# Layer norms of a two-block transformer kernel taken apart: per quarter of the input, and per sequence inside the first attention's loop

**Profiler page.** One profiled execution on the slowest core, in us unless ns is written; L12 is line 12 of the kernel. 1 busy time (PEld: TensorE's weight loads), 2 busy tenths in 40 slices (PEclk: granted clock), 3 DMA queues, 4 the chain that ended last, 5 costly groups with the idle time before them and its releaser, 6 DMA issues.

```text
span 3670.7 us, 111952 instructions
## 1 busy us (share of the span) xinstructions
PE 3393.0 (92%) x43110; PEld 2185.3 (60%) x43110; DVE 2973.0 (81%) x3085; ACT 2103.3 (57%) x3325; POOL 2427.3 (66%) x2565
## 2 busy tenths in 40 slices
PE   6999937999999999999999999999999999999984
PEld 4666615666656666666666666666656666666653
DVE  4555577889888898888888888988888888989875
ACT  3555525666656566566666565665656665656652
POOL 0000027878787788787787787887777887878761
PEclk7999958999999999999999999999999999999997
DMA  2000000111121111111111111112111111111111
GB/s 68 1 0 0 1 0 23 34 33 32 41 51 38 30 29 33 52 44 37 33 32 35 47 41 33 32 32 53 44 37 31 34 30 46 44 36 32 32 34 34
DMA packets 92808, 121.09 MB, mean 33 GB/s; under 512 B 24896, under 2 KB 43072, under 8 KB 92480
## 3 DMA queue, kind: packets, MB, share of 16 engines
q1 hardware_dynamic: 81680, 102.71, 11.2%
q10 hardware_dynamic: 10800, 13.87, 1.3%
HBM read 20.01 MB, written 2.10 MB: 6 GB/s over the span
## 4 chain that ended last, share of the span: by engine, by line
PE 65%; DVE 16%; issue 9%; ACT 4%; POOL 2%; SPq 2%; DMA 1%; DVEq 0%; ACTq 0%; POOLq 0%
PE quad L603 16%; PE bank L696 8%; PE bank L653 6%; PE wide L638 6%; PE quad L616 4%; PE wide L676 4%; PE bank L751 4%; PE wide L444 4%; DVE area_d L1565 3%; PE wide L678 3%; PE quad L737 3%; DVE area_d L1549 2%; DVE sumsq L1540 2%; PE bank L401 2%; PE quad L413 2%
## 5 line engine op out<-in xcount | busy, mean ns | idle before, releaser
L1293 POOL TENSOR_TENSOR area_d<-area_d 128x1024 f32<-128x1024 f32 x384 | 907.7, 2364 | 148.9 <-DVE area_d L1549 113.3
L603 PE MATMUL quad<-w_qkv_sb,shifted 128*128 128x512 f32 x1536 | 742.5, 607 | 28.5 <-ACT v_odd L1019 19.2
L1302 POOL TENSOR_TENSOR area_d<-area_d,rnorm 128x1024 f32<-128x1024 f32 x384 | 745.5, 1941 | 31.1
L653 PEld LDWEIGHTS bank<-ident_f,area_d 128*128 128x128 f32 x3072 | 362.2, 142 | 291.2 <-issue 212.4
L983 ACT ACTIVATE squares<-quad 128x1024 f32<-128x1024 f32 x384 | 393.0, 1023 | 234.5 <-PE quad L603 234.5
L1549 DVE TENSOR_TENSOR area_d<-quad,table 128x1024 f32<-128x1024 f32 x384 | 467.3, 1217 | 63.7 <-ACT squares L983 60.7
L1565 DVE TENSOR_TENSOR area_d<-quad,table 128x1024 f32<-128x1024 f32 x384 | 467.1, 1216 | 48.2 <-ACT squares L983 45.7
L653 PE MATMUL bank<-ident_f,area_d 128*128 128x128 f32 x3072 | 479.3, 279 | 17.8 <-POOL area_d L1302 11.1
L1540 DVE TENSOR_REDUCE sumsq<-squares 128x16 f32<-128x1024 f32 x384 | 460.0, 1208 | 0.0
L603 PEld LDWEIGHTS quad<-w_qkv_sb,shifted 128*128 128x128 f32 x1536 | 273.4, 194 | 256.2 <-issue 213.1
L1012 ACT ACTIVATE area_c<-bank 128x512 f32<-128x512 f32 x384 | 226.6, 590 | 344.0 <-PE bank L653 343.8
(11 more groups left out here) (129 smaller groups left out, 5649.4 us busy)
## 6 DMA issues: line engine op xcount, KB each, us to landing
band<-area_c SPq DMA_DIRECT2D x1440, 64.0 KB
w_qkv_sb<-in_w_qkv ACTq DMA_DIRECT2D x15, 512.0 KB, 3.6
w_o_sb<-in_w_o ACTq DMA_DIRECT2D x5, 512.0 KB, 5.6
resid<-in_x SPq DMA_DIRECT2D x4, 512.0 KB, 6.0
result<-resid SPq DMA_DIRECT2D x4, 512.0 KB, 3.2
w_sb<-in_w ACTq DMA_DIRECT2D x5, 341.0 KB, 3.5
w_qkv_sb<-in_w_qkv SPq DMA_DIRECT2D x3, 512.0 KB, 6.4
w_sb<-in_w ACTq DMA_DIRECT2D x5, 192.0 KB, 2.5
```

What stands on the lines that cost most here:

```text
L603: last = mm(unit_ps[u % 2][:, i * CHUNK:(i + 1) * CHUNK], shifted[odd][:, tile * P:(tile + 1) * P], w_qkv_sb[:, at:at + CHUNK], start=True ...
L653: last = mm(turn_ps[:, i * P:(i + 1) * P], rotated[:, u, at:at + P], ident_f[:, :], start=True, stop=True, is_transpose=True)
L1293: tt(rotated[:, u, :], rotated[:, u, :], by_sin[:, u % 2, :], ALU.add).then_inc(rotation_done, 1)
L1302: tt(unit, unit, rnorm[:, tile, side, :].unsqueeze(2).broadcast_to([P, HEADS, HEAD_DIM]), ALU.mult)\
```

**Old kernel.**

| what | value |
|---|---|
| time, median of 3 runs | 3673.17 us |
| the profiled execution's own time | 3672.51 us |
| its span | 3670.7 us |
| PE busy | 3393.0 us (92%) |
| DVE busy | 2973.0 us (81%) |
| ACT busy | 2103.3 us (57%) |
| POOL busy | 2427.3 us (66%) |
| 0 to 20 us: PE busy, granted clock | 3.97 us, 1.00 |
| 20 to 60 us: PE busy, granted clock | 27.24 us, 0.51 |
| 60 to 100 us: PE busy, granted clock | 38.13 us, 0.89 |
| 100 to 500 us: PE busy, DVE busy, granted clock | 350.65 us, 211.28 us, 0.95 |
| 500 to 540 us: PE busy, DVE busy, granted clock | 15.48 us, 31.50 us, 0.63 |
| 540 to 560 us: PE busy, granted clock | 13.54 us, 0.76 |

**Task.**

```python
def _layernorm(x, axis=-1): ...            # over the last axis, 128 values; no gain, no bias

def _L0_attn_ref(x, ...):                   # x: (16, 256, 128) float32; 16 heads of 8
    xd = (x @ W_down).reshape(b, t, h, s)
    keys, queries = ...einsum(xd, tokeys) * scale, ...einsum(xd, toqueries) * scale
    values = ...einsum(xd, tovalues)
    attn = softmax(einsum(queries, keys))   # all 256 x 256 of a head
    out = einsum(attn, values).reshape(b, t, e)
    return out @ W_unify + b_unify

def _L0_ffn_ref(x, ...):                    # 6 layers
    for i in range(DEPTH):
        x = attn_layer(shift_tokens(x), ...) + x     # local windows of 32, 16 heads of 64
        x = ffn_layer(shift_tokens(x), ...) + x
    return x

def reference(...):
    x = x + _layernorm(_L0_attn_ref(_layernorm(x), ...))
    x = x + _layernorm(_L0_ffn_ref(_layernorm(x), ...))
    return x
```

**Modification.** Norm 0 is computed per quarter (`ln_input`): the first quarter ahead of the attention, the other three behind the steps -1, 0 and 1 of its loop. The memsets come first, and the loads of the weights and constants are issued behind the input's first quarter and ahead of the other three. Norms 1 and 2 are computed per sequence inside the loop: a step of VectorE has, for the sequence two behind, `centre_seq`, `variance_seq`, `add_normed_seq` (residual plus norm 1), the same centring and variance of the residual, and `scale_seq`. TensorE turns the sequence three behind (`turn_normed_seq`) and ScalarE writes it to `stream`. Norms 1 and 2 between the stages, and the 32 turns there, are gone. The memset of `band` moves from VectorE to GpSimd.

```diff
+        seq_y, seq_xc, seq_sq = (area_c[:, i * TOKENS:(i + 1) * TOKENS].rearrange("p (t d) -> p t d", t=TILES)
+                                 for i in range(3))
+        seq_sum, seq_ss = sb("seq_sum", [P, TILES]), sb("seq_ss", [P, TILES])
+        seq_var, seq_rstd = sb("seq_var", [P, TILES]), sb("seq_rstd", [P, TILES])
...
         @block.sync
         def _(sp):
-            for c in range(LN_PARTS):
+            def load_x(c):
                 rows = slice(c * LN_TILES, (c + 1) * LN_TILES)
                 sp.dma_start(resid[:, rows, :], x.rearrange("(n p) d -> p n d", p=P)[:, rows, :]).then_inc(in_x[c], 16)
-            sp.dma_start(ident_f[:, :], ident).then_inc(in_const, 16)
-            sp.dma_start(mask_f[:, :], mask).then_inc(in_const, 16)
-            sp.dma_start(rope_sb[:, :, :, :], rope).then_inc(in_const, 16)
+
+            load_x(0)
             sp.dma_start(w_down_sb, w_down).then_inc(in_first, 16)
             sp.dma_start(qk_pad_sb, qk_pad).then_inc(in_first, 16)
             sp.dma_start(v_block_sb, v_block).then_inc(in_first, 16)
             sp.dma_start(w_unify_sb, w_unify).then_inc(in_first, 16)
             sp.dma_start(one_rows[:, :], ones_at).then_inc(in_first, 16)
             sp.dma_start(b_unify_sb, b_unify.partition_broadcast(P)).then_inc(in_first, 16)
+            sp.dma_start(ident_f[:, :], ident).then_inc(in_const, 16)
+            sp.dma_start(mask_f[:, :], mask).then_inc(in_const, 16)
+            sp.dma_start(rope_sb[:, :, :, :], rope).then_inc(in_const, 16)
+            for c in range(1, LN_PARTS):
+                load_x(c)
             load_scales(sp, 0)
             load_q(sp, 0)
...
+                elif place == 1:
+                    pe.wait_ge(a_y_sb, nth_of_used(n - 1, 1, 0))
                 elif place != 0:
-                    pe.wait_ge(a_y_sb, nth_of_used(n - 1, 1, 0))
+                    pe.wait_ge(stream_ready, nth(n - 2, 1, 0))
...
+            def turn_normed_seq(n, place):
+
+                pe.wait_ge(seq_scaled, nth(n, 2, 1))
+                if place != SEQS - 1:
+                    pe.wait_ge(a_y_sb, nth_of_used(n + 1, 1, 0))
+                else:
+                    pe.wait_ge(stream_ready, nth(n - 1, 1, 0))
+                for t in range(TILES):
+                    last = mm(a_o_ps[:, t * P:(t + 1) * P], seq_xc[:, t, :], ident_f[:, :], start=True, stop=True,
+                              is_transpose=True)
+                last.then_inc(seq_turned, 1)
...
                 if now:
                     a_turn_max(*this, 0)
                     a_scores(*this, 1)
+                if before3:
+                    turn_normed_seq(*oldest)
+                if now:
                     a_keys(*this, 0, 0)
                 if before:
...
-            for c in range(SEQS * TILES // 4):
-                pe.wait_ge(ln_scaled, nth(1, LN_PARTS, 4 * c // LN_TILES))
-                if c >= 2:
-                    pe.wait_ge(stream_ready, c - 1)
-                for i in range(4):
-                    last = mm(proj[c % 2][:, i * P:(i + 1) * P], ln_xc[:, 4 * c + i, :], ident_f[:, :],
-                              start=True, stop=True, is_transpose=True)
-                last.then_inc(x_turned, 1)
 
...
-            def ln_square(i):
-                for c in range(LN_PARTS):
-                    act.wait_ge(ln_centred, nth(i, LN_PARTS, c))
-                    rows = slice(c * LN_TILES, (c + 1) * LN_TILES)
-                    av(ln_sq[:, rows, :], ln_xc[:, rows, :], ACT.Square).then_inc(ln_squared, 1)
-
-            ln_square(0)
+            def ln_square(i, c):
+                act.wait_ge(ln_centred, nth(i, LN_PARTS, c))
+                rows = slice(c * LN_TILES, (c + 1) * LN_TILES)
+                av(ln_sq[:, rows, :], ln_xc[:, rows, :], ACT.Square).then_inc(ln_squared, 1)
+
+            ln_square(0, 0)
...
+            def square_seq(n, place, i):
+
+                act.wait_ge(seq_centred, nth(n, 2, i))
+                if i > 0 or place != 0:
+                    act.wait_ge(seq_ss_done, nth(n, 2, i - 1))
+                av(seq_sq[:, :, :], (seq_y if i == 0 else seq_xc)[:, :, :], ACT.Square).then_inc(seq_squared, 1)
+
+            def take_normed_seq(n, place):
+                act.wait_ge(seq_turned, nth(n, 1, 0))
+                av(stream[:, bass.ds(n, 1), 1:TOKENS + 1].rearrange("p a n -> p (a n)"), a_o_ps[:, 0:TOKENS], ACT.Copy)\
+                    .then_inc(stream_ready, 1)
...
                 if before:
                     a_exponentials(*old, 3, 1)
+                if before2:
+                    square_seq(*older, 0)
+                if before3:
+                    take_normed_seq(*oldest)
                 if now:
                     a_exponentials(*this, 0, 0)
                 if before:
...
+                if before2:
+                    square_seq(*older, 1)
+                if now:
                     a_exponentials(*this, 1, 1)
...
-            for place in (-1, 0, 1):
+            for place in range(-1, 3):
                 a_step(place, place)
-            with nc.Fori(2, SEQS - 1, engines=[act.engine], hint_back_edge=True) as seq:
+                if place + 2 < LN_PARTS:
+                    ln_square(0, place + 2)
+            with nc.Fori(3, SEQS - 1, engines=[act.engine], hint_back_edge=True) as seq:
                 a_step(seq)
-            for place in (SEQS - 1, SEQS):
+            for place in range(SEQS - 1, SEQS + 3):
                 a_step(place, place)
-
-            ln_square(1)
-            ln_square(2)
-            for c in range(SEQS * TILES // 4):
-                act.wait_ge(x_turned, c + 1)
-                if c == 0:
-                    act.wait_ge(zero_ready, 2)
-                av(stream[:, 2 * c:2 * c + 2, 1:TOKENS + 1], proj[c % 2][:, :].rearrange("p (s n) -> p s n", s=2),
-                   ACT.Copy).then_inc(stream_ready, 1)
+            act.wait_ge(zero_ready, 2)
...
-            for i in range(3):
-                ln_power(i)
+            def seq_power(n, first=False):
+                for i in range(2):
+                    pool.wait_ge(seq_var_done, nth(n, 2, i))
+                    if i > 0 or not first:
+                        pool.wait_ge(seq_scaled, nth(n, 2, i - 1))
+                    power(seq_rstd[:, :], seq_var[:, :], TILES).then_inc(seq_rstd_done, 1)
+
+            ln_power(0)
+            seq_power(0, True)
+            with nc.Fori(1, SEQS, engines=[pool.engine], hint_back_edge=True) as n:
+                seq_power(n)
+            pool.wait_ge(a_keyed, SEQS * 2 * A_GROUPS)
+            pool.wait_ge(a_mixed, SEQS * A_GROUPS)
+            pool.wait_ge(a_ot_ps, SEQS * 2)
+            nc.gpsimd.memset(band[:, :, :], 0.0).then_inc(band_clear, 1)
+            pool.wait_ge(band_clear, 1)
...
-            def layernorm(i, src, ready=None, scale=True, use=None):
...
+            def ln_centre(src, c):
+                rows = parts[c]
+                then(red(stat_sum[:, rows], src[:, rows, :], X, ALU.add))
+                then(ts(stat_mean[:, rows], stat_sum[:, rows], 1.0 / DIM, None, ALU.mult))
+                tt(ln_xc[:, rows, :], src[:, rows, :], wide(stat_mean, rows), ALU.subtract).then_inc(ln_centred, 1)
+
+            def ln_variance(i, c):
+                rows = parts[c]
+                dve.wait_ge(ln_squared, nth(i, LN_PARTS, c))
+                then(red(stat_ss[:, rows], ln_sq[:, rows, :], X, ALU.add))
+                ts(stat_var[:, rows], stat_ss[:, rows], 1.0 / DIM, EPS, ALU.mult, ALU.add).then_inc(ln_var, 1)
+
+            def ln_input(c):
+                dve.wait_ge(in_x[c], 16)
+                ln_centre(resid, c)
+                ln_variance(0, c)
 
             for used in (attn_added, table_ready, a_y_sb):
                 dve.sem_inc(used, 1)
             dve.sem_inc(ff_added, FF_STEPS)
             dve.sem_inc(ff_gated, GATED)
-            layernorm(0, resid, ready=lambda c: dve.wait_ge(in_x[c], 16), scale=False)
-            dve.wait_ge(ln_centred, LN_PARTS)
             then(nc.vector.memset(flat[:, :], 0.0))
             then(nc.vector.memset(a_v[:, :, :, A_DIM:A_DIM + 1], 1.0))
             then(nc.vector.memset(a_nmax[:, :, :], 0.0))
+            nc.vector.memset(stream[:, 0:SEQS, 0:1], 0.0).then_inc(zero_ready, 1)
+            nc.vector.memset(k_t[:, :, 0:WINDOW], 0.0).then_inc(zero_ready, 1)
+            ln_input(0)
...
             def a_add_bias(n, place):
                 dve.wait_ge(a_y_ps, nth(n, 1, 0))
-                tt(y_all[:, bass.ds(n * TILES, TILES), :], a_o_ps[:, 0:TOKENS].rearrange("p (t d) -> p t d", t=TILES),
+                if place != 0:
+                    dve.wait_ge(seq_scaled, nth(n - 1, 2, 0))
+                tt(seq_y[:, :, :], a_o_ps[:, 0:TOKENS].rearrange("p (t d) -> p t d", t=TILES),
                    b_unify_sb[:, :].unsqueeze(1).broadcast_to([P, TILES, DIM]), ALU.add).then_inc(a_y_sb, 1)
+
+            def centre_seq(n, place, i):
+
+
+                src = seq_y[:, :, :] if i == 0 else resid[:, bass.ds(n * TILES, TILES), :]
```

(125 more changed lines are left out.)

21 lines of the change are left out of this document (removed).

**Effect.** New time over old: 0.9762, so faster.

The changed kernel took 3586.6 us (median of 4 runs, 3583.27 to 3591.34), the kernel before 3673.72 us in its runs beside it: a ratio of 0.9762, 95% interval 0.9728 to 0.9797.

The account below looks back on a forecast made before the run. It took TensorE to bound the attention loop's steps and VectorE alone the part between the stages. Terms of -40.5, +12.5 and -10 summed to -38: 3635 us, 8 times in 10 between 3616 and 3652 us.

Parts of the forecast that it names:

- Two norms between the stages: Between the stages: removing norms 1 and 2 there saves 53.5 us, their replacement costs 13, net -40.5 us.
- The tail: After the last sequence: bias, two small norms, a turn and a copy, some 17 short instructions in sequence, estimated 13 us.
- A step of the loop: In about 14 full attention steps: centring ahead of the lowering makes each 0.9 us longer, +12.5 us in all.
- The prefix: Before the attention: first scaling near 13 instead of 29.00, -16 us; the other quarters give back 6, net -10.
- the sum is -38: 3635 us: Whole kernel: the terms -40.5, +12.5 and -10 add up to -38 us, giving 3635 us.
- a ring of waits that costs 3.8 us a step: In the loop: norms' ring over VectorE, ScalarE, GpSimd delays TensorE 3.8 us in 14 steps, +53; with -50, 3676 us.

**Why the prediction was wrong.**

It forecast 3635 us and 38 us of gain; the kernel took 3587 and gained 87. The direction was right, the size was not.

**What was right in part: the stretch that the diff works on.** From the start to the copy that begins the layers, the two traces are 37.9 us apart, where the sum was 38. That match is in part luck. Over all kernels that were traced, six without the change needed 515.3 to 532.8 us for this stretch (mean 523.4) and four with it 485.8 to 496.5 (mean 490.4), idle instructions included: 33 us. With all of the change's work in the kernel and all engines' code for the layers back at its old places, the whole kernel gained 26 us (ratio 0.9928), some 7 us of idle instructions at its start included. The three terms of the sum:

- Two norms between the stages, forecast -40.5 (53.5 gone, 13 in their place): from the last bias to the layers' first copy it was 55.4 us and is 9.8, so -45.6, and within 1 us of that in every trace. The tail was mis-sized: 13 us forecast, and 8.5 measured up to the point where the forecast ended, ahead of a table load of 1.28 us. GpSimd's power of 2 columns took 0.70 us, where that of 8 columns took 1.65.
- A step of the loop, forecast +0.9 us and +12.5 in all: 26.94 us instead of 25.94, and +12.7 from the second bias to the last. The cause is the one named: a sum and a centring of 0.42 us each ahead of the lowering, TensorE idle for 0.65 us and turning two tiles in 0.44.
- The prefix, forecast -10 (-16 at the first scaling, 6 given back by the other three quarters): the first scaling came at 14.12 instead of 29.00 (-14.9), but 5.0 us of it was left at the second bias. What was given back is mis-sized, 9.9 us and not 6, and it is not the price of the quarters alone. 9.4 us of it went in one step of 35.4 us, in which TensorE was busy for 33.95 us and stood at the lower of its two levels, 1.2 instead of 2.4 GHz, for 20.5 us; another kernel with the same quarters took 26.8 us for that step, none of it recorded at half clock. Without the change the same point varied too: the second bias came at 113.9 to 114.3 us in three kernels and at 125.5 to 127.3 in three others, with the same prefix. The quickest with the change had it at 113.6. So the term may be near nothing; the clock and the quarters were not told apart.

**The step that failed: "the sum is -38: 3635 us".** The sum ended where the diff's lines end. It gave the six layers, 2962 us of the 3671, no term at all, and no width of the range; their source is unchanged, and that was taken to mean that their time is. They took 2920.4 us, 41.7 less.

**The main cause of the gain beyond the forecast is where the layers' code lies in each engine's instruction stream.** With idle instructions that put all four engines' code back, and all of the change's work still in the kernel, the layers took 2961.7 us against 2962.1 before and 2920.4 with the change, and the kernel took 3647.6 us. A layer takes the 16 sequences in eight pairs, 0 to 7. Pairs 4 to 6 run in a rolled loop, in which no instruction is fetched, and there the two kernels agree within 0.03 us a pair. The other pairs run through unrolled code, with 22 fetches in pairs 7 and 0 around one boundary of two layers, and before the change three engines stood still at bad places in it. On GpSimd and VectorE a packet of instructions starts within each such pause; on TensorE none does, so there only the dependence on the place is shown, and not that it waits for a fetch:

- GpSimd between two short dependent operations of a Newton chain, idle for 3.5 to 3.9 us once per boundary. With 10 instructions more ahead of it, as the change has them, the kernel before took 3663.6 us (ratio 0.9966) and the pause was gone; with 1 more the pause moved by one operation and the time did not fall (ratio 1.0023); with 128 more, the change's 10 and 118 idle ones, it was back at the same line and the changed kernel took 3599.6 us.
- VectorE ahead of its first product of a layer, 2.9 to 3.1 us. With 36 memsets ahead of its code and nothing else the kernel before took 3655.6 us (ratio 0.9951), and the first pair of a layer 62.25 instead of 66.10 us.
- TensorE ahead of the last of 128 equal matmuls in the third pair of a layer, 1.4 to 1.8 us. With the change it was gone; with TensorE's code alone put back it stood there again (1.2 to 1.9 us), and the third pair went from 64.77 to 66.13 us, just what it took before.

GpSimd's, VectorE's and ScalarE's code together, moved in the kernel before, brought 26.9 us of the 41.7 in the layers; TensorE's, put back alone in the changed kernel, cost 9.9 us there, one trace against one. That leaves 4.9 us, which no run gives to one engine. The shares depend on each other: GpSimd's code alone brought 15.7 us in the kernel before and VectorE's alone 19.6, more than all three together.

**The clock adds to it in part.** After a pause TensorE is idle for a time, and its granted clock may fall some us later. In the trace before, at the boundary of the fifth and sixth layer, GpSimd's pause ended at 3039.6; TensorE was busy for 9.06 of the 11.20 us from 3041.0 on and then stood at half clock from 3052.2 to 3055.6. From the first layer's last pair on, the time at half clock was 34.1 us before, 6.8 after, and 37.5 with all four engines' code put back. If a microsecond at half clock costs at most half of it, up to 14 of the 41.7 us went this way. That is an estimate, and not every pause has this price: with GpSimd's pause alone put back, the layers took 10.8 us more with only 3.4 us at half clock.

The rival, that the norms inside the loop hand something on to the layers, has fallen: with them in place the layers ran as slowly as before, and without them, with three engines' code moved, they ran 26.9 us faster. The strongest way to the other side, a ring of waits that costs 3.8 us a step, did not come either: 1.0 was measured.

Three things stay open. What TensorE waits for in the third pair is not shown. Why the executions with TensorE's code put back spread from 3600 to 3617 us was not looked into. Nor were ScalarE's pauses undone one by one: the one ahead of `shifted` (2.4 to 2.7 us) stands in both kernels; the one ahead of `k_t` (1.4 to 1.7 us) stands after only and comes with the 48 instructions by which the change moves ScalarE's code, since the kernel before has it too when its code is moved so, at 3657.6 us with it against 3655.6 without.

The fetches fit what the Trainium skill says in "Runtime: NRT & Kernel Launch", section "Instruction fetch mechanics": an engine's instruction memory is a FIFO that its sequencer refills block by block. That page has blocks of 16 KiB, 256 instructions, for all engines and calls the cost of crossing one mostly hidden. The trace has 16384 bytes on one queue but 8192 on the other, GpSimd's pause came back after 128 instructions, and it was not hidden: 3.4 to 4.0 us wherever it stood. Here the measurement decides.

**What to carry to other kernels.**

A change that adds or removes instructions ahead of a long unrolled stretch moves the places at which every engine's code runs out, so that a stretch whose source is the same may run 1.4% faster or slower; look for idle time, above all if it is put down to "issue", that stands at the same line in each round, and count the instructions ahead of it. Before a gain or a loss is credited to an edit, compare the stretches that it doesn't touch, and undo the shift with idle instructions at the head of the stream. Idle instructions can move such a pause off the path that sets the time: 36 memsets on VectorE alone were worth 18 us here (ratio 0.9951), and 10 places on GpSimd 12 us (0.9966). A stretch of one trace against the same stretch of another is a weak measure of a few us: the first stretch of kernels with the same work in it differed by up to 17 us here.

**What the runs showed of the hardware that was not expected.**

- An engine stands still at such a place in its code for 3.4 to 4.0 us (GpSimd), 2.9 to 3.3 us (VectorE, where the profile shows it as "issue") and 1.0 to 1.9 us (TensorE), and on GpSimd one added instruction moved the place by one instruction. That GpSimd and VectorE wait there for a fetch is inferred from this and from the packet of instructions that starts inside each pause; TensorE's pause has none inside it.
- The same place comes back when the code stands 128 instructions further on, on GpSimd and on VectorE (3.37 and 2.89 us in the runs that did so).
- The profile can put such a pause down to another engine: VectorE's 3.08 us ahead of its first product stood under ScalarE's squares, though 36 memsets on VectorE alone took it away.
- The same prefix can take some 12 us more or less: with the same work up to it, the second bias came at 114 us in three kernels and at 125 to 127 in three others.
- GpSimd's memset of 128x4608 took 3.94 us, VectorE's 3.90; its power of 128x2 took 0.70 us and of 128x8 1.65.
